# First attention: the first half's convolution taps move among the score sums, two value products move ahead of the second softmax

## What was changed

The six tap matmuls of the first half (three taps, two channel blocks) are issued between the score pairs of the first half, into banks 2 and 3, which they hold from then on. The second half's scores are therefore turned into bank 1 instead of bank 2, the state sums go to banks 6 and 7 instead of 2 and 3, and `kv_sum` is cut into its two channel blocks. TensorE turns the first half's weights, and spreads the weights of offsets 0 and 1, before the second half's scores are turned. On VectorE the state's masking goes behind the last score product, then come value products 0 and 1, then the second softmax; its norm, the low term's reciprocal and its split each stand one product later. Values start at ring slot 4, so that the first two do not touch the scores' slots. The feature-map transposes (`fkv_tile`) are issued two ahead of the score pair (10, 11) and six behind it, before four and four.

```diff
+EARLY_TAPS = [[(0, 0)], [(0, 1)], [(1, 0)], [(1, 1), (2, 0)], [(2, 1)]]
+        def value_slot(u):
+            return (u + 4) % NPROD
...
@@ ScalarE, ripple
                 middle_part(seq, 0)
+                evacuate_w3T(seq, 0, 0)
+                evacuate_w3T(seq, 0, 1)
                 act.wait_ge(qk_summed, nth(seq, qk_summed, 21))
                 act.activation(sT, PS[:, 0], ACT.Copy).then_inc(sT_ready, 1)
-                evacuate_w3T(seq, 0, 0)
-                evacuate_w3T(seq, 0, 1)
@@ VectorE, soft_max
-                    bank = PS[:, 1 + hf].rearrange("p (t j w) -> p t j w", t=TH, j=NJ)
+                    bank = PS[:, 1].rearrange("p (t j w) -> p t j w", t=TH, j=NJ)
@@ VectorE, ripple
-                    if u == 18:
-                        low_state()
-                dve.wait_ge(qk_summed, nth(seq, qk_summed, 21))
+                low_state()
...
-                soft_max(1)
                 for o in range(NO + 1):
                     values(0, o)
                     own_add(0, o)
                     if o == 1:
+                        soft_max(1)
+                        dve.wait_ge(qk_summed, nth(seq, qk_summed, 21))
+                    if o == 2:
                         soft_norm(1)
-                    if o == 2:
+                    if o == 3:
                         low_z()
-                    if o == 4:
+                    if o == 5:
                         soft_split(1)
@@ TensorE, scores_to_tokens
                     if hf == 1:
-                        pe.wait_ge(kvbd_ready, nth(seq, kvbd_ready, 2))
+                        pe.wait_ge(w3T_ready, nth(seq, w3T_ready, 2))
@@ TensorE, spread_weight
+                    if u == 1:
+                        pe.wait_ge(kvbd_ready, nth(seq, kvbd_ready, 2))
@@ TensorE, tap
-                def tap(hf, n):
-                    if n == 0 and hf == 0:
-                        pe.wait_ge(soft, nth(seq, soft, 15))
+                def tap(hf, n, cs=range(NC)):
+                    if n == 0 and hf == 0 and cs[0] == 0:
+                        pe.wait_ge(elu_ready, nth(seq, elu_ready, 1))
...
-                    for c in range(NC):
+                    for c in cs:
@@ TensorE, ripple
                 for p in range(5):
                     scores((2 * p, 2 * p + 1))
+                    for n, c in EARLY_TAPS[p]:
+                        tap(0, n, (c,))
                 scores_to_tokens(0)
-                for t in range(4):
+                for t in range(2):
                     fkv_tile(t)
-                for p in range(5):
-                    scores((10 + 2 * p, 11 + 2 * p))
-                    if p == 0:
-                        for t in range(4, T):
-                            fkv_tile(t)
-                    if p == 2:
-                        kv_sum()
+                scores((10, 11))
+                for t in range(2, T):
+                    fkv_tile(t)
+                scores((12, 13))
+                kv_sum(0)
+                scores((14, 15))
+                scores((16, 17))
+                weights_to_channels(0, (0, 1))
+                kv_sum(1)
+                weights_to_channels(0, (2,))
+                scores((18, 19))
+                spread_weight(0, 0)
                 scores((20,))
-                weights_to_channels(0, (0, 1))
+                spread_weight(0, 1)
                 scores_to_tokens(1)
-                between = {0: [(weights_to_channels, 0, (2,))], 1: [(low_z,)], 2: [(tap, 0, 0)], 3: [(low, 0)],
-                           4: [(tap, 0, 1), (low, 1)], 6: [(accumulate, 0, 0), (low, 2)], 7: [(tap, 0, 2), (low, 3)],
-                           8: [(accumulate, 0, 1)], 10: [(weights_to_channels, 1, (0, 1))],
+                between = {2: [(low_z,)], 4: [(low, 0)], 5: [(low, 1)], 6: [(accumulate, 0, 0), (low, 2)],
+                           7: [(low, 3)], 8: [(accumulate, 0, 1)], 10: [(weights_to_channels, 1, (0, 1))],
                            11: [(accumulate, 0, 2), (weights_to_channels, 1, (2,))]}
-                for o in range(NO + 1):
+                for o in range(2, NO + 1):
                     spread_weight(0, o)
```

More of the change, by code:

```diff
@@ L373, in build @@
         fkv_ready = sem("fkv_ready", 8)
-        kv_psum = sem("kv_psum", 1)
+        kv_psum = sem("kv_psum", 2)
         kvbd_ready = sem("kvbd_ready", 2)
@@ L594, in ripple @@
                                 pool.wait_ge(wv_pool, nth(seq, wv_pool, pool_adds(4 * hf + g) - 1))
-                            pool.tensor_tensor(prods[:, u % NPROD], prods[:, u % NPROD],
-                                               prods[:, (u - 1) % NPROD], ALU.add)\
+                            pool.tensor_tensor(prods[:, value_slot(u)], prods[:, value_slot(u)],
+                                               prods[:, value_slot(u - 1)], ALU.add)\
                                 .then_inc(wv_pool, 1)
@@ L1019, in low_state @@
                 def low_state():
-                    dve.wait_ge(kv_psum, nth(seq, kv_psum, 1))
+                    dve.wait_ge(kv_psum, nth(seq, kv_psum, 2))
                     for c in range(NC):
-                        dve.tensor_tensor(kvbd[:, c], PS[:, 2 + c, 0:P], sameheads[:], ALU.mult)
-                        dve.tensor_scalar(zsel[:, c], headof[:, c], PS[:, 2 + c, P:P + 1], None, ALU.mult)\
+                        dve.tensor_tensor(kvbd[:, c], PS[:, 6 + c, 0:P], sameheads[:], ALU.mult)
+                        dve.tensor_scalar(zsel[:, c], headof[:, c], PS[:, 6 + c, P:P + 1], None, ALU.mult)\
                             .then_inc(kvbd_ready, 1)
@@ L1046, in values @@
                     pair = 4 + 2 * (u % 2)
-                    dst = prods[:, u % NPROD]
+                    dst = prods[:, value_slot(u)]
                     if o == LOW:
@@ L1083, in own_add @@
                         dve.wait_ge(wv_prod, nth(seq, wv_prod, u + 1))
-                        dve.tensor_tensor(prods[:, u % NPROD], prods[:, u % NPROD], prods[:, (u - 1) % NPROD],
+                        dve.tensor_tensor(prods[:, value_slot(u)], prods[:, value_slot(u)], prods[:, value_slot(u - 1)],
                                           ALU.add).then_inc(wv_own, 1)
                         dve.wait_ge(wv_own, nth(seq, wv_own, own_adds(4 * hf + g)))
-                soft_max(1)
                 for o in range(NO + 1):
@@ L1410, in scores_to_tokens @@
                     if hf == 1:
-                        pe.wait_ge(kvbd_ready, nth(seq, kvbd_ready, 2))
+                        pe.wait_ge(w3T_ready, nth(seq, w3T_ready, 2))
                     for t in range(TH):
-                        last = pe.transpose(PS[:, 1 + hf, P * t:P * t + P], sT[:, P * t:P * t + P], ident[:])
+                        last = pe.transpose(PS[:, 1, P * t:P * t + P], sT[:, P * t:P * t + P], ident[:])
                     last.then_inc(stok_psum, 1)
@@ L1428, in fkv_tile, with kv_sum @@
                     last.then_inc(fkv_psum, 1)
-                def kv_sum():
+                def kv_sum(c):
                     pe.wait_ge(fkv_ready, nth(seq, fkv_ready, T))
-                    for c in range(NC):
-                        for t in range(T):
-                            last = pe.matmul(PS[:, 2 + c, 0:P + 1], fkv[:, t, c, 0:P], fkv[:, t, c, P:2 * P + 1],
-                                             start=(t == 0), stop=(t == T - 1))
+                    for t in range(T):
+                        last = pe.matmul(PS[:, 6 + c, 0:P + 1], fkv[:, t, c, 0:P], fkv[:, t, c, P:2 * P + 1],
+                                         start=(t == 0), stop=(t == T - 1))
                     last.then_inc(kv_psum, 1)
@@ L1489, in spread_weight @@
                     last.then_inc(wbc_psum, 1)
-                def tap(hf, n):
-                    if n == 0 and hf == 0:
-                        pe.wait_ge(soft, nth(seq, soft, 15))
-                    elif n == 0:
+                def tap(hf, n, cs=range(NC)):
+                    if n == 0 and hf == 0 and cs[0] == 0:
+                        pe.wait_ge(elu_ready, nth(seq, elu_ready, 1))
+                    elif n == 0 and hf == 1:
                         pe.wait_ge(low_ready, nth(seq, low_ready, 4))
                         pe.wait_ge(w3T_ready, nth(seq, w3T_ready, 4))
-                    for c in range(NC):
+                    for c in cs:
                         b = PAD + HALF * hf - TAPS[n]
@@ L1507, in accumulate @@
                         for c in range(NC):
-                            pe.matmul(PS[:, sum_bank(hf) + c], ident[:], prods[:, (u - 1) % NPROD, c],
+                            pe.matmul(PS[:, sum_bank(hf) + c], ident[:], prods[:, value_slot(u - 1), c],
                                       start=False, stop=False)
@@ L1513, in accumulate @@
                     for c in range(NC):
-                        last = pe.matmul(PS[:, sum_bank(hf) + c], ident[:], prods[:, u % NPROD, c], start=False, stop=(g == 3))
+                        last = pe.matmul(PS[:, sum_bank(hf) + c], ident[:], prods[:, value_slot(u), c], start=False,
```

(1 more changed line is left out.)

## The program it belongs to

```python
qkv = x @ Wqkv                                   # 8 heads of 32 channels
offsets = [0, 1, 2, 4, ..., 512]                 # 11 distances back in time
sc = einsum('bhsd,bhskd->bhsk', qh, kg) / sqrt(d)   # kg, vg: k, v at those distances
w = softmax(where(valid, sc, -inf))
tele = einsum('bhsk,bhskd->bhsd', w, vg)
conv_h = causal depthwise convolution of v, 7 taps
fq, fk = elu(qh) + 1, elu(kh) + 1
kv = einsum('bhsd,bhse->bhde', fk, vh)
z = einsum('bhsd,bhd->bhs', fq, fk.sum(2))
low = einsum('bhsd,bhde->bhse', fq, kv) / (z + 1e-6)
h = tele + conv_h + low
out = x + h @ Wo
```

## Baseline

| what | before |
|---|---|
| time, median of 3 runs | 2548.91 us (2546.91 to 2549.14) |
| the profiled execution's own time | 2552.35 us |
| its span | 2550.6 us |
| mean granted TensorE clock | 0.926 |
| TensorE busy | 2037.2 us (80%) |
| VectorE busy | 1928.2 us (76%) |
| ScalarE busy | 1236.1 us (48%) |
| GpSimd busy | 980.5 us (38%) |

### Profiler output for the unedited kernel

The page is one execution under the profiler, slowest core; times in us unless marked ns, Lnnn a source line. Parts: engine busy times, 40 slices in busy tenths (PEclk is TensorE's granted clock), DMA queues, the critical chain, the costliest instruction groups (busy, mean ns, idle before and its releaser), DMA issues. The chain is left out here.

```text
span 2550.6 us, 23440 instructions
## 1 busy us (share of the span) xinstructions
PE 2037.2 (80%) x7248; PEld 976.8 (38%) x7248; DVE 1928.2 (76%) x2550; ACT 1236.1 (48%) x1763; POOL 980.5 (38%) x542
## 2 busy tenths in 40 slices
PE   5887878878788787886888878788787887978778
PEld 2352243522445233452344423444243442534324
DVE  3878858697676976769777796777957689587894
ACT  4227642376424854148531584316843168332683
POOL 3334802257032660417504084041830429213391
PEclk9998989989899999998999988999899998999989
DMA  3002000030000300012000210002100020000200
GB/s 98 1 17 58 9 18 1 17 66 0 18 1 17 66 1 18 1 34 49 1 18 1 54 29 1 19 0 58 25 1 18 17 50 17 1 18 17 50 17 17
DMA packets 36228, 58.59 MB, mean 23 GB/s; under 512 B 7200, under 2 KB 26912, under 8 KB 36064
## 3 DMA queue, kind: packets, MB, share of 16 engines
q1 hardware_dynamic: 36064, 56.60, 8.9%
HBM read 14.64 MB, written 8.39 MB: 9 GB/s over the span
## 5 line engine op out<-in xcount | busy, mean ns | idle before, releaser
L608 POOL TENSOR_TENSOR arena<-arena 128x1024 f32<-128x1024 f32 x208 | 485.9, 2359 | 288.0 <-DVE arena L1257 266.7
L595 POOL TENSOR_TENSOR arena<-arena 128x1024 f32<-128x1024 f32 x96 | 227.6, 2375 | 697.7 <-DVE arena L1058 598.3
L1257 DVE TENSOR_TENSOR_SCAN arena<-PS,arena 128x1024 f32<-128x1024 f32 x144 | 321.2, 2271 | 7.1 <-PE PS L1638 7.0
L1657 PE MATMUL PS<-arena,phasesum 128*32 128x512 f32 x832 | 304.0, 616 | 0.0
L1403 PE MATMUL PS<-arena,headsum 128*32 128x512 f32 x672 | 191.6, 659 | 93.6 <-DVE arena L960 93.6
L641 ACT ACTIVATE h<-xs,neg_mr,rstd 128x256 f32<-128x256 f32 x192 | 99.6, 589 | 320.1 <-DVE neg_mr L944 320.1
L1386 PE MATMUL PS<-arena,wqkv 128*128 128x512 f32 x432 | 226.5, 674 | 30.2 <-ACT arena L667 22.0
L960 DVE TENSOR_TENSOR arena<-arena 128x1024 f32<-128x1024 f32 x168 | 201.3, 1245 | 3.8
L796 ACT ACTIVATE PS<-arena,theta 128x1024 int32<-128x1024 f32 x128 | 142.8, 1116 | 116.5 <-DVE h L1197 58.9
L1353 PE MATMUL PS<-hT,w_in_q 128*128 128x512 f32 x256 | 141.7, 700 | 45.4 <-ACT arena L806 45.4
L1062 DVE TENSOR_TENSOR arena<-PS,arena 128x1024 f32<-128x1024 f32 x112 | 133.9, 1221 | 49.3 <-PE PS L1487 38.6
(11 more groups left out here) (187 smaller groups left out, 4048.0 us busy)
## 6 DMA issues: line engine op xcount, KB each, us to landing
arena<-arena SPq DMA_DIRECT2D x256, 128.0 KB, 2.4
x_in<-in_x_dram SPq DMA_DIRECT2D x9, 1024.0 KB, 5.3
out_dram<-arena SPq DMA_DIRECT2D x8, 1024.0 KB, 4.8
wqkv<-in_Wqkv_dram SPq DMA_DIRECT2D x1, 768.0 KB, 6.8
kernelof<-const_kernelof_dram SPq DMA_DIRECT2D x1, 512.0 KB, 6.1
xs<-in_W_in_q_dram SPq DMA_DIRECT2D x1, 512.0 KB, 8.6
mask<-const_mask_dram SPq DMA_DIRECT2D x1, 384.0 KB, 6.0
arena<-const_spread_dram SPq DMA_DIRECT2D x1, 384.0 KB, 6.8
```

The lines of the kernel that those rows point to most:

```text
L595: pool.tensor_tensor(prods[:, u % NPROD], prods[:, u % NPROD], prods[:, (u - 1) % NPROD], ALU.add)\
L608: pool.tensor_tensor(g[:, part], g[:, part], qpT[:, q], ALU.mult).then_inc(done, 1)
L1257: dve.tensor_tensor_scan(g[:, a], flat, trig_ring[n % 3][:, a], 0.0, ALU.mult, ALU.add)\
L1657: mm = pe.matmul(PS[a:a + 32, 6 + hf], phasesum[:], num_ring[n % NNUM][:, part, HALF * hf:HALF * hf + HALF], start=(mh == 0 and part == 0) ...
```

## Forecast, written ahead of the run

VectorE carries the first attention's chain, fed by TensorE and GpSimd. Per sequence -2.65 + 1.9 + 1.5 = +0.75 us, then about 2.0 us of waits go: net -1.25, times eight -10 us, giving 2539 us, range 2523 to 2553.

## Timing with the edit

Run time stayed within half a per cent, up by 0.38%.

The changed kernel takes 2559.47 us (median of 6 runs, 2556.56 to 2561.51) against 2549.02 us for the kernel before in runs beside it: a ratio of 1.0038, 95% interval 1.0028 to 1.0048. It is slower, by about 10.5 us or 1.3 us per sequence.

What follows compares the result with a forecast made beforehand.

Steps and rivals of the forecast that it cites:

- start 1.9 us later: First attention, second softmax: starts 1.9 us after 1032.29, as TensorE does half the state sum, transposes, scores and a spread first.
- two value products fill VectorE's idle time: VectorE ahead of the second softmax: two value products, about 2.65 us, stand in 3.34 us of idle time; -2.65 us per sequence.
- The taps were to cost nothing: TensorE's score sums: six tap matmuls cost nothing, at most two (0.9 us) going into a 1.22 us gap.
- One more delay by GpSimd: Second softmax on VectorE: GpSimd's adds start inside it and stretch about one more step, partly hidden; +1.5 us per sequence.
- The relief of TensorE: Value stage: with the taps gone, about 2.0 of VectorE's 2.71 us of waits go in each sequence.
- The way to a slower kernel: GpSimd delays softmax, norm and split 2 us each, add waits eat TensorE's relief: 2561 us; chance of over 0.2% slower 0.16.

## Review

### Why the prediction was wrong

It forecast 2539 us, ten faster; the kernel took 2559.5, ten slower. The main cause: more of TensorE's work was put ahead of the second softmax, on the very engine that softmax waits for. The softmax was forecast to start 1.9 us later and started 3.2 to 5.7 us later, 36.5 us in sum over the eight sequences where the forecast had 15.2. With half of the state sum moved up into an earlier idle time of TensorE, and one group of weight transposes moved behind a score pair, the kernel took 2542.6 us, about 17 us less, with nothing else changed; the stretch from the second softmax to the end of its split, in which GpSimd's adds delay VectorE, took 19.9 us in both. These two moves take back all of the slowdown.

The steps, one by one:

- The prediction let two value products fill VectorE's idle time and had the second softmax start 1.9 us later. This is the step that failed. The idle time did exist (3.34 us), but what ended it was TensorE, and the first product needs half of TensorE's state sum (1.84 us), weight transposes (0.48 and 0.32 us) and a spread (0.54 us) first, in the same queue as the last scores. That is 3.2 us at full clock; the prediction named these pieces and booked 1.9 us, no more than its own 1.92 us for the half of the state sum. At full clock (sixth to eighth sequence) the sum of the last score product ended 2.7 us later than before, and the second product, which waits for one more spread, held VectorE for another 0.5 us. So the second softmax started 3.2 us later, and the 2.65 us of products brought nothing: VectorE's idle time there was 0.46 + 3.34 us before and 1.01 + 1.81 + 0.96 us after, 3.8 us both times.
- The clock was not in the sum at all. In the second to fifth sequence TensorE ran partly at its half level (granted 0.72 to 0.73 over 6 us) right ahead of the second softmax, which then started 5.4 to 5.7 us later than before instead of 3.2. Some 1.6 us of the difference is this half clock (the rest of a score pair took 3.17 us instead of 1.90), the remaining 0.5 to 0.8 us was there by the end of the last score product. In the kernel with the state sum moved up the clock stayed at full level in that place in every sequence, and the softmax started 42.1 to 42.9 us after the first score product, against 43.9 to 46.4. The three sequences at full clock improved too, by 1.6 to 2.3 us (attention's end from 100.7 to 101.2 us down to 98.9 to 99.6 us), so the queue costs without the clock as well.
- The taps were to cost nothing among the score sums, two matmuls being put at 0.9 us. The prediction's own row has 1.88 us for a tap of two matmuls, as four records; 0.9 is what two of those records take. A tap of one channel block took 1.06 to 1.13 us at full clock, and the two in one gap 1.99 us, against a gap of 1.22. The first softmax started 0.2 us late where the first 8 us of the scores had a granted clock of 0.79, and 0.6 to 1.0 us late where they had 0.57 to 0.59. The early taps are still a gain: alone they gave 2546.3 us against 2551.0, a ratio of 0.9978.
- One more delay by GpSimd, partly hidden, was put at 1.5 us. The mechanism held and the size was short: the stretch from the second softmax to the end of its split lost 6.1 us when GpSimd's first adds were cut to a few columns, and 3.5 us in the kernel before, so 2.6 us more. The Trainium skill, in "SBUF — State Buffer", under "SBUF: two separate sides", says that a VectorE instruction with two SBUF inputs and a GpSimd instruction that reads SBUF take a shared port pair as an exclusive lock for the whole instruction, whichever starts first. The trace agrees: a 192-element step of 0.36 us took 2.02 us; the add had started 0.5 us before it, and the step ended 0.2 us behind the add.
- The relief of TensorE was to take 2.0 of 2.7 us of later waits. Close: from the end of the split to the low product VectorE took 1.5 us less, with the one product that now stands before that end counted off.
- The way to a slower kernel was named as GpSimd's adds delaying the softmax, its norm and its split by 2 us each while the relief is eaten, at 2561 us. That the time is near is in part luck. The delays came about (1.7, 2.1 and 2.4 us), but the kernel before has 3.4 of these 6.1 us too, and the relief was not eaten. The kernel with the state sum moved up has the same delays and is faster than the kernel before. With these adds cut short in both kernels the changed one was still 21.9 us slower (2542.0 against 2520.1), of which some 14 us are by an estimate the clock's: it fell ahead of the second softmax in seven sequences of that kernel, and an attention in which it falls ends 2 us later.

At full clock the terms add up: +0.6 (softmax later, less the products) + 2.9 (delays and short waits) - 1.5 is +2.0 us, and the attention of the sixth and eighth sequence ended at 101.2 us against 99.2 in an ordinary sequence before. With low clock it was +4. The attentions together took about 20 us more; about 11 of these came back outside the attention, where the changed kernel met fewer stretches of half clock, as in the first feed-forward layer (18.0 us against 19.3 in the fourth sequence). Nothing in the prediction foresaw that; the loss in the attentions alone is about twice the loss that was measured.

That two products ahead of the second softmax gain anything, even with the state sum moved up, is not shown: that kernel (ratio 0.9968 to the kernel before, 0.9956 to 0.9981) and the one with the early taps alone (0.9978, 0.9968 to 0.9987) are not told apart by their times, and at the same granted clock of the first scores the attention ended 0.5 us later in the first of them (98.9 against 98.4 us).

What stays open: why TensorE's clock fell ahead of the second softmax in four sequences and not in three, with the same instructions and the same 1.99 us of idle time just before. One thing goes with it: in the changed kernel, and in the same kernel with GpSimd's adds cut short, the clock fell there in all eleven sequences whose first 8 us of scores had a granted clock of 0.57 to 0.59, and in none of the three that had 0.79 (the first sequences left out); with the state sum in that idle time it fell in none, though three of them had 0.57 to 0.58 at the start. Open too are how the 17 us divide between the state sum and the transposes, which were moved together, and a clean cost of the reordering without the taps, since the kernel that was run for it (2573.9 us) put a tap in front of a spread that VectorE needed, a wait of 2.1 us that the changed kernel does not have.

### What to carry to other kernels

Before work is moved into an idle time, look at what ends that idle time: if the moved work needs the same engine first, the wait is only renamed. Then list what the feeding engine must now do between the last input and the wait, in its own order, and look for idle time of that engine a little earlier, where part of it can go. Price a filler by what one row of the same form took at the clock of the place where it will stand, not by dividing a row by its count. And run the parts of a change apart: here one part gained alone, and the other is not shown to add anything to it.

### What the runs showed of the hardware

- A lone score product into 32 columns of the array took as long as two into different column groups: 1.90 us (4 records) and 1.91 us (8 records). The Trainium skill, in "TensorEngine Tiling (Array Packing)", under "Key Properties", says that different tiles can work in parallel; the pairs in this trace agree.
- Cutting the first two groups' GpSimd adds to 16 columns took 30.8 us off the kernel before, where VectorE's stretched steps add up to 27 us in eight sequences. In the changed kernel it took off 17.5 us (about 21 by the ratios to the kernel before, which was 1.9 us slower beside the later run), where they add up to 49 us. What VectorE got back there was spent again: the attention's end came 4.4 us earlier per sequence where the second softmax starts at 46.4 us in both, 103.2 to 98.8, and the first feed-forward layer was back at 19.4 us from 18.0. TensorE's clock also fell ahead of that softmax in three more sequences.
- TensorE's granted clock moved between its two levels at different places in different sequences of one loop: 0.57 over the first 8 us of the scores in the fourth sequence and 0.79 in the seventh. The change in the attention moved the time of the first feed-forward layer, whose code is untouched, by 1.3 to 1.7 us in seven of eight sequences.
